# Choosing three batches of rows beside the last products, and rounding the first weights in pieces, in a gated mixture block

### Which function is being tuned?

```python
x = x + tanh(g_xattn[0]) * einsum('emk,enk->emn', fp8(layernorm(x)), fp8(ctx_2048))   # "hidden"
# _L0_ffn_ref is applied to h = layernorm(x):
k = 128                                            # 1024 * 0.125
scores = einsum('btd,d->bt', h, w_router)
_, idx = top_k(scores, k); idx = sort(idx, axis=-1)
sel, sel_scores = h[b, idx], scores[b, idx]
x_sel, pos = sel.reshape(4 * k, D), idx.reshape(4 * k)
q, kk, v = rms_norm(x_sel, ln1_w) @ (wq, wk, wv) + (bq, bk, bv)   # then rotary by pos
x1 = x_sel + softmax(causal(q @ kk.T)) @ v @ wo
processed = x1 + silu(h2 @ w_gate) * (h2 @ w_up) @ w_down          # h2 = rms_norm(x1, ln2_w)
gate = sigmoid(sel_scores)
out = h.at[b, idx].set(gate * processed + (1 - gate) * x_sel)
x = x + tanh(g_ffn[0]) * out
```

### Which lines change?

`choose_rows` becomes, for the first three batches, part of the last steps of `gated_cross_attention`: the facts of a token are split into bfloat16 pieces on POOL at steps 25 and 26, and marking, placing, the one-hot matrices and the reading of row numbers go into steps 28 to 32 on DVE, with their small matmuls between the products. The comparisons of the 24 units are dealt out as 3 a step up to step 29, then 5 and 6, and 2 of the last batch in step 32. The last batch is ranked in halves: half its scores are spread and compared in the first block, the other half in `choose_rows`. The last base row is scaled and stored in `choose_rows`. The first weights are loaded in steps 25, 26, 29 and 30; `w_top` 0 is rounded in two pieces (steps 27, 28) and `w_rest` 0 in four (steps 29 to 32), and those of slot 1 in `choose_rows` in place of the start of `attention`. The inverse root is taken of the chosen rows (128x4) and not of all tokens (128x32). The last batch is normalised and turned in two halves. The memory of the buffers is laid out so that the pieces needed across blocks keep their place (`late_buffers`, left out). Of `choose_rows` the diff shows the new text without the removed lines.

```diff
+def compare_half(dve, g, c, half, score_row, above, tie):
+    b, H = g.LAST, g.NT // 2
+    own = g.token_facts[:, SCORE, b * g.NT + c:b * g.NT + c + 1]
+    row = score_row[:, half * H * P:(half + 1) * H * P]
+    if c // H != half:
+        return dve.tensor_scalar(above, row, own, None, ALU.is_gt if c < half * H else ALU.is_ge)
+    at = c % H * P
+    dve.tensor_scalar(above[:, at:], row[:, at:], own, None, ALU.is_gt)
+    if at:
+        dve.tensor_scalar(above[:, :at], row[:, :at], own, None, ALU.is_ge)
+    return dve.scalar_tensor_tensor(tie, row[:, at:at + P], own, g.before[:, :], ALU.is_equal, ALU.mult, accum_out=g.last_ranks[:, c, 2:3])
+def count_half(act, g, c, half, above):
+    return act.activation(above, above, ACT.Copy, accum_out=g.last_ranks[:, c, half:half + 1])
...
+def split_facts(pool, g, part, tiles):
+    c, S = g.choose, g.choose.S
+    pieces = [c.facts[:, 2 + n * N_FACTS:2 + (n + 1) * N_FACTS, tiles] for n in range(3)]
+    rest = g.token_facts
+    for n in range(2):
+        pool.tensor_copy(pieces[n], rest[:, :, tiles]).then_inc(S["pieces_ready"], 1)
+        pool.wait_ge(S["pieces_ready"], part * 5 + 2 * n + 1)
+        pool.tensor_tensor(c.rest[n][:, :, tiles], rest[:, :, tiles], pieces[n], ALU.subtract).then_inc(S["pieces_ready"], 1)
+        pool.wait_ge(S["pieces_ready"], part * 5 + 2 * n + 2)
+        rest = c.rest[n]
+    pool.tensor_copy(pieces[2], rest[:, :, tiles]).then_inc(S["pieces_ready"], 1)
+def mark_chosen(dve, g, b):
+    c, S = g.choose, g.choose.S
+    dve.tensor_reduce(c.rank[:, b, :], g.ranks[:, b, :, :] if b < g.LAST else g.last_ranks[:, :, :], AX, ALU.add).then_inc(S["ranked"], 1)
+    dve.wait_ge(S["ranked"], b + 1)
+    dve.tensor_scalar(c.chosen[:, b, :], c.rank[:, b, :], float(K_SEL), None, ALU.is_lt).then_inc(S["chosen"], 1)
+def make_one_hot(dve, g, b, ps_place):
+    c, S = g.choose, g.choose.S
+    NT = g.NT
+    dve.wait_ge(S["placed"], b + 1)
+    dve.scalar_tensor_tensor(c.place_at[:, b, :], ps_place[:, :NT], 1.0, c.chosen[:, b, :], ALU.add, ALU.mult).then_inc(S["place_at"], 1)
+    dve.wait_ge(S["place_at"], b + 1)
+    if b >= 2:
+        dve.wait_ge(S["located"], b - 1)
+    dve.tensor_tensor(c.one_hot[b % 2][:, :, :], c.place[:, :].unsqueeze(1).broadcast_to([P, NT, K_SEL]),
+                      c.place_at[:, b, :].unsqueeze(2).broadcast_to([P, NT, K_SEL]), ALU.is_equal).then_inc(S["hot"], 1)
+def read_found(dve, g, b, ps_facts):
+    c, S = g.choose, g.choose.S
+    here = slice(b, b + 1)
+    dve.wait_ge(S["located"], b + 1)
+    dve.tensor_reduce(c.pos[:, here], ps_facts[:, 0:2], AX, ALU.add).then_inc(S["pos_found"], 1)
+    dve.tensor_reduce(c.found[:, b, :], ps_facts[:, 2:FACTS].rearrange("p (i n) -> p n i", i=3), AX, ALU.add).then_inc(S["row_found"], 1)
+    dve.wait_ge(S["pos_found"], b + 1)
+    dve.tensor_tensor(g.idx[:, here], c.pos[:, here], c.batch_first[:, here], ALU.add).then_inc(S["idx_found"], 1)
+def place_rows(pe, g, b, ps_place):
+    c, S = g.choose, g.choose.S
+    NT = g.NT
+    pe.wait_ge(S["consts"], CONSTS)
+    pe.wait_ge(S["chosen"], b + 1)
+    if b:
+        pe.wait_ge(S["place_at"], b)
+    pe.matmul(ps_place[:, :NT], c.after[:, :], c.chosen[:, b, :], start=True, stop=False)
+    for t in range(NT - 1):
+        last = pe.matmul(ps_place[:, t + 1:NT], c.ones[:, :P], c.chosen[:, b, t:t + 1].broadcast_to([P, NT - 1 - t]),
+                         start=False, stop=t == NT - 2)
+    last.then_inc(S["placed"], 1)
+def locate_rows(pe, g, b, ps_facts, ready):
+    c, S = g.choose, g.choose.S
+    NT = g.NT
+    pe.wait_ge(S["pieces_ready"], ready)
+    pe.wait_ge(S["hot"], b + 1)
+    if b:
+        pe.wait_ge(S["row_found"], b)
+    for t in range(NT):
+        last = pe.matmul(ps_facts[:, 0:FACTS], c.one_hot[b % 2][:, t, :], c.facts[:, :, b * NT + t], start=t == 0, stop=t == NT - 1)
+    last.then_inc(S["located"], 1)
...
-            return range((r - RANKING - 1) * PER_STEP, (r - RANKING) * PER_STEP) if RANKING < r <= TILES else ()
+            if r == TILES - 2:
+                return range(15, 20)
+            if r == TILES - 1:
+                return range(20, 26)
+            if r == TILES:
+                return range(26, 28)
+            return range((r - RANKING - 1) * PER_STEP, (r - RANKING) * PER_STEP) if RANKING < r < TILES else ()
...
+                    for m, first in ((0, RANKING + 1), (1, RANKING + 5)):
+                        for i in range(2):
+                            if r == first + i:
+                                g.weights.load_half(sp, m, i, qkv_block(g, 0, m)[i])
...
+                    if r > TILES - 4 and r <= TILES:
+                        pool.wait_ge(S["products"], r)
+                        g.weights.first_lo(pool, 0, r - TILES + 3)
...
+                    if r == RANKING + 1:
+                        pool.wait_ge(S["products"], RANKING)
+                        set_consts(pool, nc, g)
+                    if r == RANKING + 2:
+                        pool.wait_ge(S["batch_scored"], RANKED)
+                        split_facts(pool, g, 0, slice(0, RANKING))
...
-                    rank(ranked_in(r)[:2])
+                    if r == TILES - 4:
+                        dve.wait_ge(S["counted"], NT)
+                        mark_chosen(dve, g, 0)
+                    if r == TILES - 2:
+                        make_one_hot(dve, g, 0, ps_place)
+                    rank(ranked_in(r)[:2] if r < TILES else ())
+                    if r == TILES - 1:
+                        read_found(dve, g, 0, ps_facts[0])
+                        make_one_hot(dve, g, 1, ps_place)
+                    if r == TILES:
+                        dve.wait_ge(S["counted"], RANKED * NT)
+                        mark_chosen(dve, g, 2)
+                        read_found(dve, g, 1, ps_facts[1])
+                        rank(ranked_in(r)[:1])
                     if closes_group(r + 13):
                         scales_of_tiles((r + 13) // GROUP)
                     if is_tile(r - 1):
...
-                        batch = slice(r - NT, r)
+                    if is_tile(r - 1) and (r in HALVES or r % NT == 0):
+                        batch = HALVES.get(r, slice(r - NT, r))
                         dve.wait_ge(S["x1_rstd"], r)
                         dve.wait_ge(S["scored"], r)
-                        dve.tensor_tensor(g.scores[:, batch], g.scores[:, batch], g.token_facts[:, RSTD, batch], ALU.mult).then_inc(S["batch_scored"], 1)
+                        dve.tensor_tensor(g.token_facts[:, SCORE, batch], g.token_facts[:, SCORE, batch], g.token_facts[:, RSTD, batch], ALU.mult).then_inc(S["batch_scored"], 1)
+                    if r == TILES - 2:
+                        dve.wait_ge(S["counted"], 2 * NT)
+                        mark_chosen(dve, g, 1)
+                make_one_hot(dve, g, 2, ps_place)
+                dve.wait_ge(S["batch_scored"], RANKED + 2)
+                unread = xq[0][:, :].bitcast(BF16)
+                for c in range(NT // 2, NT):
+                    dve.scalar_tensor_tensor(unread[:, (c - NT // 2) * T // 2:(c - NT // 2 + 1) * T // 2], g.shared_row[:, :T // 2], facts_of(SCORE, RANKING + c), g.choose.ones[:, :], ALU.is_ge, ALU.mult,
+                                             accum_out=g.last_ranks[:, c, 0:1])
+                rank(ranked_in(TILES)[1:])
+                read_found(dve, g, 2, ps_facts[0])
             @block.scalar
             def _(act):
                 def tally(units):
                     for u in units:
                         act.wait_ge(S["compared"], u + 1)
-                        count(act, g, u // NT, u % NT, above[u % 2]).then_inc(S["counted"], 1)
+                        if u // NT < RANKED:
+                            count(act, g, u // NT, u % NT, above[u % 2]).then_inc(S["counted"], 1)
+                        else:
+                            count_half(act, g, u % NT, 0, above[u % 2][:, :T // 2]).then_inc(S["counted"], 1)
...
+                    if r >= TILES - 2:
+                        tally(ranked_in(r)[2:])
+                    if r in (TILES - 5, TILES - 4):
+                        g.weights.first_hi(act, 0, r - TILES + 5)
+                    if r == TILES - 2:
+                        keep_last(0, ps_row[:, :])
+                    if r == TILES:
+                        keep_last(1, ps_o[0][:, :T // 2])
+                        tally(ranked_in(r)[1:])
...
+                        if r == TILES:
+                            place_rows(pe, g, 2, ps_place)
+                            pe.wait_ge(S["x1_ready"], TILES - 1)
+                            spread_last(1, ps_o[0])
+                            locate_rows(pe, g, 2, ps_facts[0], 5)
...
+                                    if r == TILES - 3:
+                                        pe.wait_ge(S["w_hi_ready"], TILES)
+                                        pe.wait_ge(S["w_lo_ready"], TILES)
+                                        place_rows(pe, g, 0, ps_place)
```

(184 more changed lines are left out.)

273 lines of the change are left out of this document (105 added, 168 removed).

### What did one profiled run look like?

The page is one execution under the profiler, slowest core; times in us unless marked ns, Lnnn a source line. Parts: engine busy times, 40 slices in busy tenths (PEclk is TensorE's granted clock), DMA queues, the critical chain, the costliest instruction groups (busy, mean ns, idle before and its releaser), DMA issues. The chain is left out here.

```text
span 1495.7 us, 19427 instructions
## 1 busy us (share of the span) xinstructions
PE 1348.0 (90%) x6486; PEld 1103.0 (74%) x6487; DVE 960.8 (64%) x1410; ACT 720.3 (48%) x1370; POOL 650.3 (43%) x436
## 2 busy tenths in 40 slices
PE   1299999999998169999999899999999999999997
PEld 0288777778776147777777788888888888888886
DVE  7989999999787677777777524265563256145312
ACT  4889999999677444444444332242322122122210
POOL 3457777776543322222222344344443434344442
PEclk9999999999999589999999999999999999999999
DMA  5667676765432422222222063333333343333331
GB/s 197 211 197 250 234 247 241 247 218 182 155 127 99 141 71 57 57 57 57 56 56 56 19 193 99 85 85 98 99 90 107 84 112 84 104 93 96 101 84 57
DMA packets 179711, 183.28 MB, mean 123 GB/s; under 512 B 6040, under 2 KB 153536, under 8 KB 179648
## 3 DMA queue, kind: packets, MB, share of 16 engines
q1 hardware_dynamic: 177344, 174.11, 37.6%
q0 software_dynamic: 2304, 8.39, 1.6%
HBM read 146.82 MB, written 35.65 MB: 122 GB/s over the span
## 5 line engine op out<-in xcount | busy, mean ns | idle before, releaser
L638 POOL TENSOR_TENSOR w_rest<-w_staged,w_top 128x2048 fp32r<-128x2048 f32 x72 | 331.8, 4609 | 582.1 <-ACT w_top L634 582.1
L634 ACT ACTIVATE w_top<-w_staged 128x2048 fp32r<-128x2048 f32 x72 | 137.8, 1913 | 232.8 <-PE ps_d L1538 124.0
L602 PE MATMUL ps_o<-w_hi,a_hi 128*128 128x512 f32 x512 | 203.9, 398 | 3.4 <-issue 3.0
L602 PE MATMUL ps_o<-w_hi,a_lo 128*128 128x512 f32 x512 | 204.0, 398 | 0.0
L602 PE MATMUL ps_o<-w_lo,a_hi 128*128 128x512 f32 x512 | 200.7, 392 | 0.0
L1511 DVE TENSOR_TENSOR o_lo<-act_t,o_hi 128x512 f32 x32 | 142.8, 4462 | 36.3 <-ACT o_hi L1455 36.3
L602 PEld LDWEIGHTS ps_o<-w_hi,a_hi 128*128 128x128 f32 x512 | 96.7, 189 | 25.2 <-issue 6.9
L1198 PE MATMUL ps_proj<-h_hi,w_top 128*128 128x512 f32 x256 | 107.2, 419 | 6.5 <-DVE w_rot L1120 5.8
L602 PEld LDWEIGHTS ps_o<-w_hi,a_lo 128*128 128x128 f32 x512 | 96.4, 188 | 20.1
L602 PEld LDWEIGHTS ps_o<-w_lo,a_hi 128*128 128x128 f32 x512 | 96.7, 189 | 19.0
L1518 DVE TENSOR_TENSOR x_t<-x_t,ps_d 128x512 f32 x32 | 22.0, 687 | 133.3 <-PE ps_d L1538 133.3
(11 more groups left out here) (288 smaller groups left out, 3097.2 us busy)
## 6 DMA issues: line engine op xcount, KB each, us to landing
x_ring<-in_x_dram SPq DMA_DIRECT2D x32, 512.0 KB, 5.6
x_ahead<-in_x_dram SPq DMA_DIRECT2D x32, 512.0 KB, 3.3
hidden_dram<-x SPq DMA_DIRECT2D x32, 512.0 KB, 4.3
out_dram<-x SPq DMA_DIRECT2D x32, 512.0 KB, 3.8
w_staged<-in_L_ffn_w_gate_dram SPq DMA_DIRECT2D x32, 512.0 KB, 4.3
w_staged<-in_L_ffn_w_up_dram SPq DMA_DIRECT2D x32, 512.0 KB, 5.5
w_staged<-in_L_ffn_w_down_dram SPq DMA_DIRECT2D x32, 512.0 KB, 4.5
c_ahead<-in_ctx_dram SPq DMA_DIRECT2D x26, 512.0 KB, 5.5
```

Source lines behind the costliest of these rows:

```text
L602: last = pe.matmul(ps_o[i][:, cols], left[i][:, k, :], right[w][:, k, cols], start=n % (3 * KB) == 0, stop=n % (3 * KB) == 3 * KB - 1)
L634: act.activation(self.hi[slot][:, :, :], self.staged[slot][:, :, :], ACT.Copy).then_inc(self.hi_ready, 1)
L638: pool.tensor_tensor(self.lo[slot][:, :, :], self.staged[slot][:, :, :], self.hi[slot][:, :, :].bitcast(F32), ALU.subtract).then_inc(self. ...
```

### How long did it take before?

| what | value |
|---|---|
| median of 3 runs | 1497.93 us (1497.27 to 1498.87) |
| the profiled execution's own time | 1497.43 us |
| its span | 1495.7 us |
| PE busy | 1348.0 us (90%) |
| DVE busy | 960.8 us (64%) |
| ACT busy | 720.3 us (48%) |
| POOL busy | 650.3 us (43%) |
| `w_rest<-w_staged,w_top` on POOL | 72 of 4609 ns, 331.8 us |
| `w_top<-w_staged` on ACT | 72 of 1913 ns, 137.8 us |

### Faster or slower?

Change in run time: +0.16%.

The changed kernel takes 1501.19 us (median of 20 runs, 1498.68 to 1504.20) against 1498.43 us (20 runs) for the kernel before, measured beside it. The ratio is 1.0016, with a 95% interval of 1.0009 to 1.0023: slower by 0.16%. The profiled execution took 1503.48 us, 2.3 us above the median, with a span of 1501.8 us, 6.1 us more than the span before.

The account below looks back on a forecast made before the run. TensorE was taken to bound the kernel nearly everywhere, except 59 us of serial small steps between the two large stages. Savings of 17.5 + 5 + 3.5 less 7 gave 19 us, so 1498 becomes 1479 us, between 1469 and 1488.

Parts of the forecast that it names:

- The last batch's row numbers: In the block that chooses rows: they exist about 12 us after its start instead of 29.6, saving 17 to 18 us.
- The part from there to the first projection: Gathering, normalising, transposing and splitting behind the row numbers: 18 us become about 13, saving 5.
- TensorE's first wait in attention: Attention's first bubble, 5.83 us behind the tables, shrinks without slot 1's rounding there, saving about 3 to 4 us.
- The first block would end 7 us later: End of the first block: work moved to VectorE and TensorE's wait for batch 1's marks cost 7 us, products included.
- The way to the other side: VectorE's backlog holds the last two tiles 15 us, tail regains nothing, gathers set the chain: 1503 us; slower given 0.02.

### Why was the prediction wrong?

I forecast 1479 us, between 1469 and 1488, as a sum of four terms; the changed kernel took 1501.19 us against 1498.43 for the kernel before (ratio 1.0016, 1.0009 to 1.0023).

**The main cause of the outcome lies outside the four terms.** The new buffers changed the distance in SBUF between the weights (stationary operand) and the activations (moving operand) of the projections, the output product and the MLP, from 0 to 192 bytes modulo 256. Products that follow each other without a wait then start 233.3 ns apart instead of 226.7, at the same granted clock of 1.00. There are 3456 such products; the 2688 behind attention lost 17 us by the traces, and the whole loss was about 20 us (1501.19 against 1481.55), which took back the whole gain. With the same instructions and the weights placed so that the distance is 0 again modulo 256, the changed kernel took 1481.55 us (ratio to the kernel before 0.9887, 0.9870 to 0.9903). With 192 unused bytes ahead of the activations, the kernel before took 1515.00 us (1.0109, 1.0092 to 1.0125); with the same bytes ahead of weights and activations together, 1498.40 us (0.9996, 0.9986 to 1.0005). The step of the prediction that failed is its unspoken one: that work outside the stretch of the change goes on at the pace it had, a term put at nothing without a reason, which measured about 20 us. The words "the memory of the buffers is laid out" stood in the change, and I had read them as costing nothing.

The Trainium skill, TensorE: Matmul & The Clock Gate, section Step-by-step: what each phase is for, has TensorE read its two operands by two independent ports of SBUF, so that loading the next weights takes no read bandwidth from a running product. By that rule alone the distance would not matter; the measured paces, 226.7 and 233.3 ns, differ from that, and they decide. What inside the memory or TensorE makes the difference, no run here shows.

**The four terms themselves:**

- *The last batch's row numbers would come 12 us into the block that chooses the rows instead of 29.6, saving 17 to 18 us.* Right: 11.45 us (511.54 to 522.99), saving 18.1.
- *The part from there to the first projection would fall from 18 us to about 13, saving 5.* Right: 11.7 us, saving 6.3.
- *TensorE's first wait in attention would shrink by 3 to 4 us, as weights are no longer rounded beside the tables.* Right, a little small: 5.83 us became 1.24, saving 4.6. The step of VectorE in the sine and cosine tables that took 4.97 us beside GpSimd's rounding (545.14 to 550.11 us, while GpSimd's instruction ran from 544.47 to 549.56) took 0.69 without it. The Trainium skill, SBUF — State Buffer, section SBUF: two separate sides, has a VectorE instruction with two inputs in SBUF and a GpSimd instruction that reads SBUF share a pair of ports, which the one that starts first holds for the whole instruction. The trace agrees: VectorE's step had two such inputs and ended 0.55 us after GpSimd's.
- *The first block would end 7 us later, for VectorE's added work and TensorE's wait for the marks of the second batch (batch 1).* Wrong in size: the block that chooses rows begins at 511.54 us instead of 494.88, 16.7 us later. I had counted the busy time that was added to VectorE and not who waits for whom in program order. About 11 us of it is the last product of the first block, which starts at 494.42 us instead of 483.49. TensorE waited 4.39 us for the marks, as forecast; but its granted clock then was 0.50 (1.2 GHz) until 488.7 us, and 12 products started 0.43 us apart instead of 0.23, some 2.4 us more that I had not counted. The other 4 us are not taken apart. About 6 us more lie between that product and VectorE's last row of the block: ScalarE stood 7.26 us at a copy placed one step too early, behind it the squares of the last tile but one waited, and VectorE stood 4.87 us for those, with the last tile's row still to be made. With that one copy moved a step later, beside the weights moved, the kernel took 1476.48 us, 4 to 5 less than without.

The first three terms less the fourth, as measured, are 18.1 + 6.3 + 4.6 - 16.7 = 12.3 us. The first projection came 7.8 us earlier and the last one 11. Without the slower pace the change is worth 17 us by the runs (1481.55 against 1498.87), within the range that I gave. In the trace of that run the first projection came 10.3 us earlier than in the kernel before (532.17 against 542.50), and the stretch from there to the output product took 308.6 us instead of 314.6 (311.7 in the changed kernel's own trace, so 3 of the 20 us were lost there). Why the first part differs by 2.6 us from the changed kernel's trace, with the same instructions, stays open; that profiled execution was 2.3 us slower than the median. In that trace, too, the block that chooses rows began 13.7 us late (508.53 against 494.88) where I had put 7, and savings above the forecast made up for it. So even with the pace unchanged, a time within the range would have been luck in part.

The way to the other side that I named was that VectorE's backlog holds the last two tiles for 15 us, that the tail regains nothing, and that the time ends at 1503 us. The delay was there in part (the last product of the block starts 10.9 us later), but the tail did regain it, as the terms above show. That 1501.19 us lie close to 1503 is chance: with the distance put back alone, the kernel took 1481.55 us.

### What carries over to other kernels?

When a change moves buffers, compare, for a kernel of products like these, the distance of stationary and moving operands modulo 256 bytes before and after, and the distance in time between back-to-back products in a stretch that the change does not touch: 222 against 216 products in 50 us, at an unchanged clock, was the whole finding. When work is slipped into a pipelined loop, ask of each new wait what stands behind it on its engine in program order, and for TensorE what its granted clock is after the wait. The forecast from busy time gave 7 us of a delay of 16.7 here.

### What did the runs show of the hardware?

With 128x128 fp32 weights and 512 moving fp32 columns, at a granted clock of 1.00, the mean time between product starts was, by the distance of moving and stationary operand modulo 256 bytes: 226.7 ns at 0 (also where the full distance differs by 256), 233.3 at 32, 228.9 at 64, 232.6 at 128, 233.3 at 192. The distances 32, 64, 128 and 256 were run once each, and other widths and types were not tried. At a distance of 0, too, a few products behind a wait of TensorE start 224 to 236 ns apart before the pace settles, and the first block and the projections, with many waits, have a mean of 228 ns.
